# Graph attention with row sums from a column of ones, negated maxima in one operation, statistics of two row halves at once, and scores in two matmuls

### What is the reference?

```python
x: (64, 256, 256) f32, adj: (256, 256) int, about 1.6% ones

# attention layer (4 heads of 64)
h = layernorm(x)
Wh = (h @ W).reshape(64, 256, 4, 64)
e = leaky_relu(s_src[:, :, None] + s_dst[:, None, :], 0.2)   # s_* = Wh . a
e = where(adj != 0, e, -inf)
alpha = nan_to_num(softmax(e, axis=2))
x = x + elu(einsum('bijh,bjhd->bihd', alpha, Wh))

# feed-forward layer, 30 steps
h = layernorm(x)
for _ in range(30):
    h = h + 0.01 * tanh(h)
    h = h * sigmoid(h)
    h = layernorm(h, ln_w, ln_b) @ W.T + b
x = x + h
```

### Which lines change?

Scores: `lr` and `rh` get 128 partitions, zeros outside the first 16, and two matmuls of 512 columns replace four of 256. Masking works with scale -1 and a minimum, so the tile holds negated scores and `neg_mx` the negated maximum; one operation gives `nmx`, and the exponential gets scale -1. Row sums: `wh` has 65 columns a head, the last of ones, so the attended product carries the sum; the reciprocal reads it from PSUM. `ps_o` goes from two halves of a bank to one tile of 260 columns. Statistics: one `bn_stats` of two interleaved row halves gives mean and sum of squares, and `bn_aggr` goes; scales are adjusted for the sums (16 = sqrt(256)). VectorE's order in a slot is new.

```diff
-        lr = sb("lr", [16, 2, 2, N], F32R)
-        rh = sb("rh", [16, 2, HEADS, N], F32R)
+        lr = sb("lr", [P, 2, 2, N], F32R)
+        rh = sb("rh", [P, 2, HEADS, N], F32R)
...
-        ps_o = ps[:, 5, :]
+        ps_o = ps[:, 5, 0:HEADS * (DH + 1)].rearrange("p (h d) -> p h d", h=HEADS)
...
+            nc.gpsimd.memset(lr[:].bitcast(F32), 0.0).then_inc(s_id, 1)
+            nc.gpsimd.memset(rh[:].bitcast(F32), 0.0).then_inc(s_id, 1)
+            nc.gpsimd.memset(wh, 1.0).then_inc(s_id, 1)
...
                     freed(pe, s_ttr, k * HBODY + s)
-                    for h in range(HEADS):
-                        last = nc.tensor.matmul(ps_e[:, h // 2, (h % 2) * N:(h % 2 + 1) * N],
-                                                lr[:, r, 0, i * P:(i + 1) * P], rh[:, r, h],
+                    for a in range(HEADS // 2):
+                        last = nc.tensor.matmul(ps_e[:, a], lr[:, r, 0, i * P:(i + 1) * P],
+                                                rh[:, r, 2 * a:2 * a + 2].rearrange("p h n -> p (h n)"),
                                                 start=True, stop=True)
...
                     freed(pe, s_att, k * HBODY + s)
                     for h in range(HEADS):
                         for jb in range(NB):
-                            last = nc.tensor.matmul(ps_o[:, i * C + h * DH:i * C + (h + 1) * DH],
-                                                    ets[:, r, h, jb], wh[:, g4, jb, h * DH:(h + 1) * DH],
+                            last = nc.tensor.matmul(ps_o[:, h], ets[:, r, h, jb], wh[:, g4, jb, h],
                                                     start=(jb == 0), stop=(jb == NB - 1))
...
-                    freed(act, s_rcp, k * HBODY + s - 3)
                     for h in range(HEADS):
                         last = nc.scalar.activation(em[:, s % ER, h], em[:, s % ER, h], ACT.Exp,
-                                                    bias=nmx[:, r, h:h + 1],
-                                                    accum_out=rs[:, s % 4, h:h + 1])
+                                                    bias=nmx[:, r, h:h + 1], scale=-1.0)
...
+            n = step(V.tensor_scalar(gw[:, :, 0:C], gw[:, :, 0:C], ROOT, None, ALU.mult))
+            dve.wait_ge(s_set, n)
...
             def slot(k, j, live):
                 g0, h0 = k * GBODY, k * HBODY
+                if live(4):
+                    s = j - 4
+                    dve.wait_ge(s_o, h0 + s + 1)
+                    freed(dve, s_rn, h0 + s - 1)
+                    V.reciprocal(rcp[:, s % 2], ps_o[:, :, DH]).then_inc(s_rcp, 1)
                 if live(0):
...
-                                                      in1=mask[:, s % NB], scale=1.0, scalar=-3e38,
-                                                      op0=ALU.add, op1=ALU.max, accum_out=mx[:, r, h:h + 1])
+                                                      in1=mask[:, s % NB], scale=-1.0, scalar=3e38,
+                                                      op0=ALU.add, op1=ALU.min, accum_out=neg_mx[:, r, h:h + 1])
                     last.then_inc(s_ttr, 1)
                 if live(4):
 
                     s = j - 4
+                    dve.wait_ge(s_rcp, h0 + s + 1)
+                    freed(dve, s_att, h0 + s - 3)
+                    V.tensor_tensor(rnorm[:, s % 4], rcp[:, s % 2],
+                                    has_edge[:, s % NB:s % NB + 1].to_broadcast([P, HEADS]),
+                                    ALU.mult).then_inc(s_rn, 1)
+                if live(0):
+                    s, r = j, j % 2
+                    dve.wait_ge(s_ttr, h0 + s + 1)
+                    freed(dve, s_exp, h0 + s - 1)
+                    V.scalar_tensor_tensor(nmx[:, r], neg_mx[:, r], SLOPE, neg_mx[:, r], ALU.mult,
+                                           ALU.min).then_inc(s_nmx, 1)
+                    e_rows = em[:, s % ER].rearrange("p h n -> p (h n)")
+                    V.scalar_tensor_tensor(e_rows, e_rows, SLOPE, e_rows, ALU.mult, ALU.min).then_inc(s_l, 1)
+                if live(4):
+
+                    s = j - 4
                     i, g4 = s % NB, (s // NB) % GBODY
-                    dve.wait_ge(s_o, h0 + s + 1)
                     dve.wait_ge(s_rn, h0 + s + 1)
                     freed(dve, s_x1, g0 + s // NB - GBODY + 1)
-                    V.tensor_tensor(att[:, g4, i].rearrange("p (h d) -> p h d", h=HEADS),
-                                    ps_o[:, i * C:(i + 1) * C].rearrange("p (h d) -> p h d", h=HEADS),
+                    V.tensor_tensor(att[:, g4, i].rearrange("p (h d) -> p h d", h=HEADS), ps_o[:, :, 0:DH],
                                     rnorm[:, s % 4].unsqueeze(2).to_broadcast([P, HEADS, DH]),
                                     ALU.mult).then_inc(s_att, 1)
-                if live(0):
-                    s, r = j, j % 2
-                    e_rows = em[:, s % ER].rearrange("p h n -> p (h n)")
-                    dve.wait_ge(s_ttr, h0 + s + 1)
-                    V.scalar_tensor_tensor(mxl[:, r], mx[:, r], SLOPE, mx[:, r], ALU.mult,
-                                           ALU.max).then_inc(s_mxl, 1)
-                    V.scalar_tensor_tensor(e_rows, e_rows, SLOPE, e_rows, ALU.mult, ALU.max).then_inc(s_l, 1)
-                    dve.wait_ge(s_mxl, h0 + s + 1)
-                    freed(dve, s_exp, h0 + s - 1)
-                    V.tensor_scalar(nmx[:, r], mxl[:, r], -1.0, None, ALU.mult).then_inc(s_nmx, 1)
...
-                if live(1):
-                    s = j - 1
-                    dve.wait_ge(s_exp, h0 + s + 1)
-                    freed(dve, s_rn, h0 + s - 1)
-                    V.reciprocal(rcp[:, s % 2], rs[:, s % 4]).then_inc(s_rcp, 1)
...
-                    for i in range(NB):
-                        last = V.bn_stats(x_st[:, r, i], xres[:, r, i])
-                    last.then_inc(s_xbn, 1)
...
-                    for i in range(NB):
-                        last = V.bn_aggr(g_mv[:, r, i], g_st[:, r, i])
-                    last.then_inc(s_gmv, 1)
...
+                    V.bn_stats(x_st[:, r].rearrange("p i s -> p (i s)"),
+                               xres[:, r].rearrange("p i c -> p c i")).then_inc(s_xbn, 1)
```

More of the change, by code:

```diff
@@ L37 @@
 SLOTS = BATCHES * STEPS * UNITS
-SETUP_STEPS = 4 + 5 + 4 * CB + 4
+SETUP_STEPS = 4 + 5 + 1 + 4 * CB + 4
 DT = 3
@@ L83, in build @@
         eps_t = sb("eps_t", [P, 8])
-        eps_sum = sb("eps_sum", [P, 8])
         gain_t = sb("gain_t", [P, 8])
@@ L108, in build @@
         xres = sb("xres", [P, 2, NB, C])
-        g_st = sb("g_st", [P, 2, NB, 6])
-        g_mv = sb("g_mv", [P, 2, NB, 2])
+        g_st = sb("g_st", [P, 2, NB, 3])
         g_ve = sb("g_ve", [P, 2, NB])
@@ L115, in build @@
         sd = sb("sd", [P, NB, 8, 4])
-        lr = sb("lr", [16, 2, 2, N], F32R)
-        rh = sb("rh", [16, 2, HEADS, N], F32R)
-        mx = sb("mx", [P, 2, HEADS])
-        mxl = sb("mxl", [P, 2, HEADS])
+        lr = sb("lr", [P, 2, 2, N], F32R)
+        rh = sb("rh", [P, 2, HEADS, N], F32R)
+        neg_mx = sb("neg_mx", [P, 2, HEADS])
         nmx = sb("nmx", [P, 2, HEADS])
-        rs = sb("rs", [P, 4, HEADS])
         rcp = sb("rcp", [P, 2, HEADS])
@@ L124, in build @@
         neg = sb("neg", [P, 2, NB, C])
-        x_st = sb("x_st", [P, 2, NB, 6])
-        x_mv2 = sb("x_mv2", [P, 2, NB, 2])
+        x_st = sb("x_st", [P, 2, NB, 3])
         x_ve = sb("x_ve", [P, 2, NB])
         x_rs = sb("x_rs", [P, 2, NB])
-        x_mv = sb("x_mv", [P, HALVES, 2])
+        x_mean = sb("x_mean", [P, HALVES])
         x_rstd = sb("x_rstd", [P, HALVES])
@@ L140, in build @@
         Q = UNITS * UF // 4
-        wh = flat[:, 0:Q].rearrange("p (g i c) -> p g i c", g=GBODY, i=NB)
+        wh = flat[:, 0:GBODY * NB * HEADS * (DH + 1)].rearrange("p (g i h d) -> p g i h d", g=GBODY, i=NB,
+                                                                h=HEADS)
         ER = 4
@@ L173, in build @@
         s_gbn = sem("g_bn")
-        s_gmv = sem("g_meanvar")
         s_gve = sem("g_ve")
@@ L187, in build @@
         s_ttr = sem("scores_masked")
-        s_mxl = sem("max_lrelu")
         s_nmx = sem("neg_max")
@@ L202, in build @@
         s_xbn = sem("x1_bn")
-        s_xmv = sem("x1_meanvar")
         s_xve = sem("x1_ve")
@@ L263, in slot @@
                     g, r = j, j % 2
-                    freed(sp, s_xmv, k * GBODY + g - 1)
+                    freed(sp, s_xbn, k * GBODY + g - 1)
                     sp.sem_inc(passed["sp"], 1)
@@ L304, in _ @@
             nc.gpsimd.memset(exponent[:], -0.5).then_inc(s_id, 1)
-            nc.gpsimd.memset(eps_t[:], EPS).then_inc(s_id, 1)
-            nc.gpsimd.memset(gain_t[:], GAIN).then_inc(s_id, 1)
+            nc.gpsimd.memset(eps_t[:], EPS * C).then_inc(s_id, 1)
+            nc.gpsimd.memset(gain_t[:], GAIN * ROOT).then_inc(s_id, 1)
             nc.gpsimd.memset(avg[:], 1.0 / C).then_inc(s_id, 1)
-            nc.gpsimd.memset(eps_sum[:], EPS * C).then_inc(s_id, 1)
-            pool.wait_ge(s_id, 12)
```

(48 more changed lines are left out.)

### What did one profiled run look like?

How to read it: one execution, slowest core, us unless ns; L and a number is a source line. 1 busy time by engine, 2 the same in 40 slices (tenths; PEclk the granted TensorE clock), 3 DMA queues, 4 the chain that set the end, 5 groups by cost and what they waited for, 6 DMA issues and landing times.

```text
span 4579.8 us, 107029 instructions
## 1 busy us (share of the span) xinstructions
PE 4382.3 (96%) x36300; PEld 4268.9 (93%) x36300; DVE 4403.5 (96%) x9464; ACT 3625.5 (79%) x5378; POOL 3677.0 (80%) x2704
## 2 busy tenths in 40 slices
PE   7898897999999998999999989999999899999998
PEld 6777786999999998999999989999999899999998
DVE  7999998999999999999999999999999999999999
ACT  5777775788888876888888868888888688888886
POOL 4676665788888886888888868888888688888886
PEclk9999997999999999999999999999999899999999
DMA  1222223000000001000000020000000100000001
GB/s 57 70 69 69 72 69 112 9 0 0 0 0 0 0 9 64 0 0 0 0 0 0 0 73 0 0 0 0 0 0 0 37 0 0 0 0 0 0 0 37
DMA packets 87702, 85.51 MB, mean 19 GB/s; under 512 B 4720, under 2 KB 87536, under 8 KB 87664
## 3 DMA queue, kind: packets, MB, share of 16 engines
q1 hardware_dynamic: 87664, 85.08, 5.9%
HBM read 51.51 MB, written 33.55 MB: 19 GB/s over the span
## 4 chain that ended last, share of the span: by engine, by line
PE 81%; DVE 11%; issue 6%; POOL 1%; DVEq 1%; ACT 0%; DMA 0%; SPq 0%; POOLq 0%; ACTq 0%
PE ps L488 57%; PE ps L506 19%; PE ps L519 3%; DVE x_sb L678 3%; DVE nmx L703 1%; DVE x_st L739 1%; PE ps L435 1%; DVE g_st L748 1%; DVE hn L723 1%; DVE mxl L698 1%; DVE state L813 1%; DVE state L784 1%; DVE neg L731 0%; PE ps L470 0%; DVE st L803 0%
## 5 line engine op out<-in xcount | busy, mean ns | idle before, releaser
L379 POOL TENSOR_TENSOR state<-state,th 128x1024 f32<-128x1024 f32 x960 | 2313.3, 2410 | 499.7 <-ACT th L613 499.7
L488 PE MATMUL ps<-w_hi,g_hi 128*128 128x256 f32 x7680 | 2230.3, 290 | 2.8 <-DVE g_lo L793 2.8
L488 PE MATMUL ps<-w_lo,g_hi 128*128 128x256 f32 x7680 | 2144.8, 279 | 0.0
L488 PE MATMUL ps<-w_hi,g_lo 128*128 128x256 f32 x7680 | 2141.7, 279 | 0.0
L813 DVE SCALAR_TENSOR_TENSOR state<-ps,rstd,c_bc 128x256 f32<-128x256 f32 x3840 | 1585.8, 476 | 122.8 <-POOL rstd L372 112.1
L593 ACT ACTIVATE g_hi<-ps 128x1024 fp32r<-128x1024 f32 x960 | 988.7, 1030 | 699.2 <-PE ps L506 699.2
L488 PEld LDWEIGHTS ps<-w_hi,g_hi 128*128 128x128 f32 x7680 | 1455.7, 190 | 3.2 <-DVE g_lo L793 3.2
L488 PEld LDWEIGHTS ps<-w_lo,g_hi 128*128 128x128 f32 x7680 | 1458.1, 190 | 0.0
L488 PEld LDWEIGHTS ps<-w_hi,g_lo 128*128 128x128 f32 x7680 | 1453.6, 189 | 0.0
L803 DVE BATCH_NORM_STATS2 st<-state 128x6 f32<-128x512 f32 x1920 | 1256.5, 697 | 0.0
L506 PE MATMUL ps<-ident,state 128*128 128x128 f32 x7680 | 1017.8, 276 | 91.9 <-issue 56.0
(11 more groups left out here) (81 smaller groups left out, 2847.5 us busy)
## 6 DMA issues: line engine op xcount, KB each, us to landing
xin<-in_x SPq DMA_DIRECT2D x64, 256.0 KB, 2.7
xres<-in_x SPq DMA_DIRECT2D x64, 256.0 KB, 2.6
x_scratch<-xres SPq DMA_DIRECT2D x64, 256.0 KB, 2.2
x_sb<-x_scratch SPq DMA_DIRECT2D x32, 512.0 KB, 8.7
out<-x_sb SPq DMA_DIRECT2D x32, 512.0 KB, 2.9
gw<-in_L_gnn_W SPq DMA_DIRECT2D x1, 256.0 KB, 2.6
a_bc<-in_L_gnn_a SPq DMA_DIRECT2D x1, 256.0 KB, 4.0
adj_i<-in_adj SPq DMA_DIRECT2D x1, 256.0 KB, 4.3
```

The source lines that it names most:

```text
L379: nc.gpsimd.tensor_tensor(state[:, u], state[:, u], th[:, j % TR], ALU.add).then_inc(f_u, 1)
L488: last = nc.tensor.matmul(ps[:, q + t // 2, t % 2 * C:(t % 2 + 1) * C], g[:, r, t, c], w[:, c], start=(n == 0), stop=(n == len(parts) - 1))
```

### What were the times without the change?

| | before |
|---|---|
| median of 3 runs | 4581.24 us (4577.5 to 4583.07) |
| profiled execution | 4581.57 us, its span 4579.8 us |
| busy: TensorE, weight load | 96%, 93% |
| busy: VectorE, ScalarE, GpSimd | 96%, 79%, 80% |
| granted TensorE clock, mean | 0.977 |

### Did it help?

Slower: a run takes 3.1% more time than it did.

The changed kernel takes 4721.74 us (4713.32 to 4727.15) against 4581.66 us for the kernel before (medians of four runs each), a ratio of 1.0306 with a 95% interval of 1.0285 to 1.0326: slower by 140 us, outside the predicted range.

A forecast was written before the change was run, and what follows sets the result against it. VectorE waiting in a loop through the single PSUM buffer was to bound the attention stage: 12.1 us a pair against 11.4, 0.35 us per row half, 128 x 0.35 = 45 us slower; predicted 4624 us, range 4565 to 4675.

The forecast's parts named there:

- the loop: Attention stage, one PSUM buffer: attended product, reciprocal, masking, small operations, slope, copy, handovers; 5.98 us, about 5.5 at average pace.
- The direction: Whole kernel: predicted slower, chance 0.71, against faster 0.2 and same 0.09.
- at the stage's average pace: Attention stage: row timings scaled down to the stage's average, 5.98 to about 5.5 us and 7.34 to about 6.7 us.
- the row half in which TensorE's other products stand in the way: Attention stage, every second row half: other products and transposes delay TensorE; about 6.7 us less 0.1 us.
- the bare loop: Attention stage, the other row half of each pair: attended product through scaled copy and handovers alone, about 5.5 us.
- The row of 7.34 us: Attention stage of the kernel before: time from one score product to the next, taken as about 6.7 us at average pace.
- The work taken off VectorE: Attention stage: negation folded, merges gone, edge product reshaped; some 1.2 us less per row half, VectorE alone about 4.5 us.
- The strongest way to the other side: Attention stage: full TensorE clock, attended product below 2 us, row half 5.4 us, total 4541 us; chance of faster 0.2.

### Why was the prediction wrong in size, though the loop was there?

**The direction and the loop held.** The prediction said that the new order of VectorE closes a loop: attended product, reciprocal at the head of the row half, masking, slope, and only then the scaled copy that lets TensorE start the next attended product. That is the main cause. The kernel before with nothing but this order and the wait at the head took 4692.91 us, its attention stage 892.0 instead of 783.1 us. The changed kernel with nothing but the copy moved ahead of the slope took 4542.03 us, its stage 714.2 instead of 898.6 us. So the late copy costs 184.4 us in this kernel, and the rest of the change in that stage is worth 68.9 us (783.1 - 714.2).

**The step that failed: the loop "at the stage's average pace".** The prediction put a pair of row halves at 12.1 us: 6.7 - 0.1 = 6.6 us for the row half in which TensorE's other products stand in the way, and 5.5 us for the bare loop. Both were scaled down from rows (7.34 and 5.98 us), as if TensorE kept the average pace that it had before. Over 31 pairs of the changed kernel they took 7.05 and 5.97 us on average, 13.0 us a pair (403.45 us / 31). The stage was forecast to grow by 45 us and grew by 115.5 us.

What the sum left out is that TensorE, once it waits more, is granted a lower clock. In the changed kernel a pair that ran at a clock of 1.00 throughout took 5.74 + 5.65 = 11.4 us, no longer than a pair before (400/35 = 11.4 us). Its neighbour, at a mean clock of 0.87, took 7.16 + 5.65 = 12.8 us. Only three of the 31 pairs escaped a fall. So the loop by itself used up the gain of the lighter work, and the loss against the kernel before came with the falls of the clock. Before, VectorE was busy for 397.47 of 400 us and set the pace, at a mean clock of 0.94; in the new loop TensorE's products are in the way themselves. The row of 7.34 us held slowed products too (an attended product of 2.37 us, where the next one took 2.00 us), so the pair without the scaling, 7.34 - 0.1 + 5.98 = 13.2 us, would have come close by luck.

The same split shows against the kernel with the copy moved, which runs the same instructions. From 200 to 600 us TensorE is busy for 333.51/61 = 5.47 us a row half in the changed kernel, at a clock of 0.88, and for 368.68/78 = 4.73 us with the copy moved, at 0.99. These 0.74 us are slower work; the idle time differs by another 0.69 us (66.5/61 against 31.3/78). Times 128 row halves that is 183 us, against the measured 184.4 us. By this account about half of the loop's price came through the clock.

One small slip stands beside it: 4581 + 45 is 4626 us, and the forecast said 4624 us.

**The loop had two suspects, and only one counted.** The prediction put the reciprocal at the head and the late copy together. With the copy behind the masking, the reciprocal at the head costs nothing more: the stage took 714.2 us with it and 717.0 us with the reciprocal moved as well. Without the slope in it, the way from the end of a product to the start of the next one is 2.8 us, and TensorE fills it with other products.

**The work taken off VectorE was judged rightly, and is real.** The forecast was some 4.5 us a row half; VectorE is busy for 353.54/78 = 4.53 us with the copy moved. In the changed kernel the loop used it up: from 300 to 700 us VectorE spent 73.3 of 400 us waiting for the attended product.

**The strongest way to the other side** needed a product below 2 us and TensorE at its full clock, and gave 4541 us. With the copy moved the kernel took 4542.03 us, with a product of 1.97 us and a clock of 0.99. That the totals agree is luck: the stage gained 68.9 us where 40 were forecast, and the feed-forward part lost 30.7 us (3827.4 against 3796.7 us). The condition was the place of the copy, which keeps TensorE busy; the clock followed.

**A term that was missing: 30 us in the unchanged feed-forward part.** The prediction left that part out. It took 3826.6 instead of 3796.7 us. Without these 30 us the kernel would still have stood at about 4692 us, above the end of the range at 4675 us. Groups from 1000 to 1600 us, of the kernel before and of the kernel after, both at a granted clock of 1.00 (busy us, mean ns):

```profile
L488 PE MATMUL ps<-w_lo,g_hi 128*128 128x256 f32 x1255 | 349.3, 278 | 0.0
```

```profile
L482 PE MATMUL ps<-w_lo,g_hi 128*128 128x256 f32 x1245 | 349.6, 281 | 0.0
```

TensorE does not wait in either; its matmuls take some 3 ns longer, and 0.8% fewer fit in (1245 against 1255). The cause stays open. The runs rule out four: what went before it (3795.6 us in the kernel before with its attention stage slowed to 892.0 us, 3826.3 us in the changed kernel with its stage cut to 717.0 us), 32 bytes of placement (3824.8 us in the changed kernel with the old addresses modulo 64 bytes, 3800.0 us in the kernel before with the new ones), the length of TensorE's program together with the form of the scores (3826.5 us with four score matmuls), and VectorE's order in the attention stage (the first two runs again). Larger shifts of the activations and the other engines' programs were not tried.

### What carries over to other kernels?

When a buffer has one copy, follow it around: the time from the end of its producer to the end of its last reader is part of a loop, and any long operation put ahead of that reader is in it. Here one slope operation of 1.2 us ahead of a 0.4 us copy turned a gain of 69 us into a loss of 115 us in its stage. When TensorE starts to wait, do not price its work at the old pace. Take its rows at both levels of the clock: here a pair of row halves took 11.4 us at a clock of 1.00 and 12.8 us at 0.87. And compare two kernels only over a stretch in which both do all the kinds of work of the stage.

### What did the runs show of the hardware that was not expected?

- The granted clock can fall again and again inside one stage. In the changed kernel it fell within a stretch in which TensorE was busy for 2.65 of 4 us and stood at 0.50 in the next, where 16 matmuls took 3.42 instead of 1.99 us. From 200 to 600 us, 1.09 instead of 0.40 us of idle time a row half went with 0.74 us more of busy time for the same instructions.
- Matmuls of unchanged instructions, with no wait and at a granted clock of 1.00, can differ by 1% between two programs (278 and 281 ns), stable in every kernel built on either one: 3795.6 to 3800.0 us for those built on the kernel before, 3824.8 to 3827.4 us for those built on the changed one.
- Merged scores did not matter: with four matmuls of 256 columns in place of two of 512 the changed kernel took 4724.29 us, against 4721.74 us with two.
